# A perceiver block's loop over context pairs in turns of two pairs, with another fill

### What is the reference?

```python
xn, ln = layernorm(ctx) * g + b, layernorm(latents) * g + b
q = ln @ Wq.T
kv = concat([xn @ Wkv.T, ln @ Wlkv.T])          # 12544 context rows, then 128 own rows
k, v = kv[..., :256], kv[..., 256:]
q, k, v = heads(q), heads(k), heads(v)          # 4 heads of 64
attn = softmax(where(mask, (rmsnorm(q) * SCALE) @ rmsnorm(k).T, -big))
x = x + (attn @ v) @ Wo.T + bo
x = x + top1_experts(layernorm(x))              # 8 experts, 256 -> 512 -> 256
x = x + top2_experts(layernorm(x))              # 8 experts, the same sizes
```

### What does the change do?

A turn of each engine's loop now works on two pairs. On TensorE the scores of two pairs stand one behind the other. For that the scores have four banks instead of two and the turned keys two buffers; the turned keys no longer have a bank of their own but share that of the keys. The latents' own keys are turned and scored in the drain instead of the fill. The fill loads the first context rows ahead of the weights and the key weights apart from the value weights, handles the first pairs ahead of the query's work, and puts extra transposes (`stay_warm`) between TensorE's waits. The code of the expert blocks stays.

```diff
-        bank = [psum(f"bank{i}", [P, 512]) for i in range(5)]
-        s_banks = psum("s_banks", [P, 2, 512])
-        bank += [s_banks[:, 0], s_banks[:, 1], psum("bank7", [P, 512])]
+        bank = [psum(f"bank{i}", [P, 512]) for i in range(4)]
+        s_banks = psum("s_banks", [P, 4, 512])
+        bank += [s_banks[:, k] for k in range(4)]
...
-        kT = sb("kT", [P, 2, 2, P])
+        kT = sb("kT", [P, 2, 2, 2, P])
...
-        XT_BANK, K_BANK, KT_BANK = bank[2], bank[3], bank[4]
-        OWN_BANK = [bank[7], bank[0]]
+        XT_BANK, K_BANK = bank[2], bank[3]
+        OWN_BANK = [K_BANK, XT_BANK]
...
         def _(sp):
             sp.dma_start(x_nat[:], t["x"][0]).then_inc(x_nat_loaded, 16)
-            sp.dma_start(wkvT[:], ...)
-            sp.dma_start(wlkvT[:], ...)
...
+            load(0, 0)
+            for name, part in (("wkT", slice(0, DL)), ("wvT", slice(DL, 2 * DL))):
+                sp.dma_start(wkvT[:, :, part], ...).then_inc(w_loaded[name], 16)
+            load(1, 1)
+            sp.dma_start(wlkvT[:], ...)
+            for i in range(2, RING):
                 load(i, i)
...
-            def step(s, r):
-                rows_rstd(s + 3, r + 3)
-                keys_rstd(s, r)
-                keys_normed(s, r)
+            def two_pairs(p, r):
+                rows_rstd(p + 1, r + 1)
+                keys_rstd(p - 1, r - 1)
+                keys_normed(p - 1, r - 1)
+                rows_rstd(p + 2, r + 2)
+                keys_rstd(p, r)
+                keys_normed(p, r)
 
...
-            def step(s, r):
-                high_probs(s - 3, r - 3, 0)
-                high_probs(s - 3, r - 3, 1)
-                keys_squared(s, r)
-                rows_T(s + 1, r + 1)
-                keys_copied(s, r)
-                high_rows(s + 2, r + 2)
-                exponential(s - 2, r - 2, 0)
-                exponential(s - 2, r - 2, 1)
-                keys_T(s - 1, r - 1)
+            def two_pairs(p, r):
+                rows_T(p, r)
+                high_probs(p - 4, r - 4, 1)
+                keys_T(p - 2, r - 2)
+                exponential(p - 3, r - 3, 0)
+                high_rows(p + 1, r + 1)
+                high_probs(p - 3, r - 3, 0)
+                keys_squared(p, r)
+                exponential(p - 3, r - 3, 1)
+                keys_copied(p, r)
+                rows_T(p + 1, r + 1)
+                high_probs(p - 3, r - 3, 1)
+                keys_T(p - 1, r - 1)
+                high_rows(p + 2, r + 2)
+                exponential(p - 2, r - 2, 0)
+                high_probs(p - 2, r - 2, 0)
+                exponential(p - 2, r - 2, 1)
+                keys_squared(p + 1, r + 1)
+                keys_copied(p + 1, r + 1)
+
...
-            def step(s, r):
-                if not isinstance(s, int):
-                    dve.wait_ge(x_stats_ready, s + 4)
-                low_probs(s - 3, r - 3, 0)
-                low_probs(s - 3, r - 3, 1)
-                rows_variance(s + 3, r + 3)
-                keys_summed(s, r)
-                low_rows_T(s + 1, r + 1)
-                keys_mean(s, r)
-                low_rows(s + 2, r + 2)
-                rows_stats(s + 4, r + 4)
-                rows_normed(s + 3, r + 3)
+            def two_pairs(p, r):
+                low_probs(p - 4, r - 4, 0)
+                low_rows_T(p, r)
+                rows_normed(p + 1, r + 1)
+                keys_mean(p - 1, r - 1)
+                low_probs(p - 4, r - 4, 1)
+                rows_stats(p + 2, r + 2)
+                low_rows(p + 1, r + 1)
+                if not isinstance(p, int):
+                    dve.wait_ge(x_stats_ready, p + 3)
+                low_probs(p - 3, r - 3, 0)
+                rows_variance(p + 2, r + 2)
+                keys_summed(p, r)
+                rows_normed(p + 2, r + 2)
+                low_probs(p - 3, r - 3, 1)
+                keys_mean(p, r)
+                low_rows_T(p + 1, r + 1)
+                rows_stats(p + 3, r + 3)
+                if not isinstance(p, int):
+                    dve.wait_ge(x_stats_ready, p + 4)
+                low_rows(p + 2, r + 2)
+                rows_variance(p + 3, r + 3)
+                keys_summed(p + 1, r + 1)
+
...
             def keys(i, r):
                 if 0 <= r < NP:
                     pe.wait_ge(xT_ready, i + 1)
                     wait_count(pe, k_in_sbuf, i)
+                    wait_count(pe, kT_ready, i - 1)
...
             def keys_T(i, r):
                 if 0 <= r < NP:
                     pe.wait_ge(kn_ready, i + 1)
                     wait_count(pe, kT_ready, i)
+                    pe.wait_ge(k_in_sbuf, i + 2 if r + 2 < NP else NP)
                     for j in range(2):
                         for c in range(2):
-                            last = turn(KT_BANK[:, (2 * j + c) * P:(2 * j + c + 1) * P], kn[:, j, c])
+                            last = turn(K_BANK[:, (2 * j + c) * P:(2 * j + c + 1) * P], kn[:, j, c])
...
             def scores(i, r):
                 if 0 <= r < NP:
                     pe.wait_ge(kT_ready, i + 1)
-                    wait_count(pe, probs_ready, 2 * i)
+                    wait_count(pe, probs_ready, 2 * (i - 1))
...
-            def step(s, r):
-                keys(s, r)
-                rows_T(s + 1, r + 1)
-                scores(s - 2, r - 2)
-                values(s - 3, r - 3, 0)
-                keys_T(s - 1, r - 1)
-                values(s - 3, r - 3, 1)
+            def two_pairs(p, r):
+                keys_T(p - 2, r - 2)
+                values(p - 4, r - 4, 0)
+                keys(p, r)
+                values(p - 4, r - 4, 1)
+                rows_T(p + 1, r + 1)
+                values(p - 3, r - 3, 0)
+                keys_T(p - 1, r - 1)
+                scores(p - 2, r - 2)
+                scores(p - 1, r - 1)
+                keys(p + 1, r + 1)
+                rows_T(p + 2, r + 2)
+                values(p - 3, r - 3, 1)
+
+            def drain(p):
+                keys_T(p - 2, p - 2)
+                pe.wait_ge(own_k_normed, 1)
+                pe.wait_ge(xT_split, NP)
+                for c in range(2):
+                    last = turn(XT_BANK[:, c * P:(c + 1) * P], own_k[:, c * P:(c + 1) * P])
+                last.then_inc(own_kT_in_psum, 1)
+                values(p - 4, p - 4, 0)
+                values(p - 4, p - 4, 1)
+                values(p - 3, p - 3, 0)
+                keys_T(p - 1, p - 1)
+                scores(p - 2, p - 2)
+                scores(p - 1, p - 1)
+                values(p - 3, p - 3, 1)
+                pe.wait_ge(own_kT_ready, 1)
+                head_scores(OWN_BANK, own_kT).then_inc(own_scores, 1)
+                for d in (2, 1):
+                    for j in range(2):
+                        values(p - d, p - d, j)
 
...
+            def stay_warm(n):
+
+                for _ in range(n):
+                    turn(bank[6][:, 0:P], ident[:])
+
+            pe.wait_ge(last_gain_ready, 1)
+            pe.wait_ge(w_loaded["wkT"], 16)
+            taken_off(bank[5][:, 0:DL], bank[6][:, 0:DL], slice(0, DL)).then_inc(taken_off_in_psum, 1)
+            pe.wait_ge(w_loaded["wvT"], 16)
+            taken_off(bank[0][:, DL:2 * DL], bank[1][:, DL:2 * DL], slice(DL, 2 * DL)).then_inc(taken_off_v_in_psum, 1)
+            rows_T(0, 0)
             pe.wait_ge(lat_ready, 1)
             for c in range(CL):
                 last = turn(bank[0][:, c * P:(c + 1) * P], lat[1][:, c * P:(c + 1) * P])
             last.then_inc(latT_in_psum, 1)
-
-            pe.wait_ge(gain_ready, 1)
-            pe.matmul(bank[4][:, 0:DH], q_gain[:, 0:1].broadcast_to([P, P]), ident[:, 0:DH],
-                      start=True, stop=True).then_inc(gain_in_psum, 1)
-            pe.wait_ge(w_loaded["wkvT"], 16)
-            pe.wait_ge(last_gain_ready, 1)
-            pe.matmul(bank[5][:], g_last, wkvT[0:CX, 1], start=True, stop=True)
-            pe.matmul(bank[6][:], b_one[:, 0], wkvT[:, 0], start=True, stop=False)
-            pe.matmul(bank[6][:], b_one[0:CX, 1], wkvT[0:CX, 1], start=False, stop=True).then_inc(taken_off_in_psum, 1)
-
+            stay_warm(6)
+            pe.wait_ge(prep_done, 1)
+            keys(0, 0)
             pe.wait_ge(latT_ready, 1)
             pe.wait_ge(w_loaded["wqT"], 16)
             for c in range(CL):
                 last = pe.matmul(bank[1][:, 0:DL], latT[:, c], wqT[:, c], start=(c == 0), stop=(c == CL - 1))
             last.then_inc(qkv_in_psum, 1)
-            rows_T(0, 0)
+            rows_T(1, 1)
             pe.wait_ge(w_loaded["wlkvT"], 16)
             for c in range(CL):
-                last = pe.matmul(bank[7][:], latT[:, c], wlkvT[:, c], start=(c == 0), stop=(c == CL - 1))
+                last = pe.matmul(bank[4][:], latT[:, c], wlkvT[:, c], start=(c == 0), stop=(c == CL - 1))
             last.then_inc(qkv_in_psum, 1)
-
-
-            pe.wait_ge(prep_done, 1)
-            keys(0, 0)
-            rows_T(1, 1)
             keys(1, 1)
-            pe.wait_ge(qk_normed, 1)
```

(242 more changed lines are left out.)

102 lines of the change are left out of this document (46 added, 56 removed).

### What did one profiled run look like?

One profiled execution on the slowest core, in us unless ns is written; L12 is line 12 of the kernel. 1 busy time (PEld: TensorE's weight loads), 2 busy tenths in 40 slices (PEclk: granted clock), 3 DMA queues, 4 the chain that ended last, 5 costly groups with the idle time before them and its releaser, 6 DMA issues.

```text
span 373.0 us, 8889 instructions
## 1 busy us (share of the span) xinstructions
PE 361.2 (97%) x2760; PEld 313.6 (84%) x2760; DVE 280.7 (75%) x798; ACT 289.8 (78%) x553; POOL 224.4 (60%) x183
## 2 busy tenths in 40 slices
PE   7869999999999999999999999999999998999997
PEld 6457888888888888888888888888888788998996
DVE  5999988988888889889888888898874324344754
ACT  1549888889888888888898888888887743884874
POOL 2577767566576575575665665765754241668375
PEclk9989999999999999999999999999999999999999
DMA  8445544334544234544201101100000000000000
GB/s 274 158 140 171 157 156 135 105 99 130 155 152 134 65 117 151 155 134 119 78 21 42 42 21 42 37 26 24 0 2 1 2 0 3 2 0 2 1 2 14
DMA packets 21322, 28.61 MB, mean 77 GB/s; under 512 B 1443, under 2 KB 16692, under 8 KB 21300
## 3 DMA queue, kind: packets, MB, share of 16 engines
q1 hardware_dynamic: 20432, 27.73, 24.1%
q10 hardware_dynamic: 868, 0.61, 0.5%
HBM read 28.20 MB, written 0.13 MB: 76 GB/s over the span
## 4 chain that ended last, share of the span: by engine, by line
PE 92%; DVE 3%; DMA 2%; issue 1%; ACT 1%; SPq 0%; POOL 0%; DVEq 0%; ACTq 0%
PE bank L866 15%; PE s_banks L883 15%; PE bank L845 13%; PE bank L902 9%; PE bank L1018 6%; PE bank L906 6%; PE bank L904 6%; PE bank L907 6%; PE bank L903 6%; PE s_banks L1007 4%; PE bank L1007 4%; DMA x_in<-in_ctx 2%; DVE x_stats L614 1%; PE bank L976 0%; PE bank L942 0%
## 5 line engine op out<-in xcount | busy, mean ns | idle before, releaser
L668 DVE TENSOR_TENSOR e_lo<-e_f,e_hi 128x512 fp32r<-128x512 f32 x98 | 85.4, 907 | 42.3 <-ACT e_hi L491 30.6
L384 POOL TENSOR_TENSOR k_rs<-k_ms,minus_half 128x8 f32<-128x8 f32 x49 | 90.8, 1853 | 23.1 <-DVE k_ms L662 23.1
L378 POOL TENSOR_TENSOR x_rstd<-x_var,minus_half 128x2 f32<-128x2 f32 x49 | 34.4, 703 | 71.4 <-DVE x_var L625 71.2
L491 ACT ACTIVATE e_hi<-e_f 128x512 fp32r<-128x512 f32 x98 | 61.5, 629 | 5.6 <-PE bank L907 1.0
L484 ACT ACTIVATE e_f<-s_banks,bias 128x512 f32<-128x512 f32 x98 | 62.7, 704 | 1.9 <-PE s_banks L883 1.9
L883 PE MATMUL s_banks<-q,kT 64*128 64x128 f32 x784 | 57.9, 288 | 0.0
L391 POOL TENSOR_TENSOR kn<-k_sb,k_rs 128x512 f32<-128x512 f32 x49 | 53.6, 1095 | 6.5
L883 PEld LDWEIGHTS s_banks<-q,kT 64*128 64x128 f32 x784 | 48.4, 190 | 8.8 <-issue 8.6
L866 PE MATMUL bank<-wk_hi,xT 128*128 128x256 f32 x196 | 51.4, 284 | 1.6 <-ACT k_sb L470 0.9
L866 PE MATMUL bank<-wk_lo,xT 128*128 128x256 f32 x196 | 50.9, 281 | 0.0
L902 PE MATMUL bank<-e_hi,x_hl 128*128 128x512 f32 x98 | 47.6, 485 | 0.0
(11 more groups left out here) (172 smaller groups left out, 756.2 us busy)
## 6 DMA issues: line engine op xcount, KB each, us to landing
x_in<-in_ctx SPq DMA_DIRECT2D x49, 192.0 KB, 2.4
w<-in_L_attn_W SPq DMA_DIRECT2D x8, 1024.0 KB, 5.9
w<-in_L_ffn_W SPq DMA_DIRECT2D x8, 1024.0 KB, 6.0
w<-in_wkvT SPq DMA_DIRECT2D x1, 512.0 KB, 4.7
w<-in_wlkvT SPq DMA_DIRECT2D x1, 512.0 KB, 5.8
w<-in_wqT ACTq DMA_DIRECT2D x1, 256.0 KB, 4.9
woT<-in_woT ACTq DMA_DIRECT2D x1, 256.0 KB, 6.2
x_nat<-in_x SPq DMA_DIRECT2D x1, 128.0 KB, 2.4
```

Source lines behind the costliest of these rows:

```text
L384: gp.tensor_tensor(k_rs[:], k_ms[:], minus_half[:, 0:2 * H], ALU.pow).then_inc(k_rs_ready, 1)
L491: act.activation(e_hi[:, j], e_f32[:, j], ACT.Copy).then_inc(e_hi_ready, 1)
L668: dve.tensor_tensor(e_lo[:, j], e_f32[:, j], e_hi[:, j].bitcast(F32), ALU.subtract).then_inc(e_split, 1)
```

### How long did it take before?

| | us |
|---|---|
| median of 3 runs | 374.82 (374.36 to 375.34) |
| the profiled execution's own time | 374.79 |
| its span | 373.0 |
| TensorE busy | 361.2 (97%) |
| VectorE busy | 280.7 (75%) |
| ScalarE busy | 289.8 (78%) |
| GpSimd busy | 224.4 (60%) |

### What did the forecast say?

The prediction took TensorE to bound the loop and VectorE the fill. From 374.8 us it took 7 us for the loop (8.3 less 1.3 for stalls) and 3.5 us for the fill: 364.3 us, range 358.5 to 371.5.

### Faster or slower?

| | before | after |
|---|---|---|
| median, us | 375.08 (374.36 to 375.69) | 363.28 (362.63 to 364.01) |
| the profiled execution's own time, us | 374.79 | 362.63 |
| its span, us | 373.0 | 360.8 |

What follows compares the result with a forecast made beforehand.

Steps and rivals of the forecast that it cites:

- TensorE bounds the loop, and only a shorter sequence of its own gains: Loop: TensorE is busy 60.00 of 60 us at 5.69 us a pair, so only shortening its own sequence saves time.
- Half of 0.20 us for leaving the 64-row products and 0.17 us for entering them, 0.19 us a pair, 8.3 us in the loop: Loop, at the scores: joining two blocks halves each pair's entry and exit cost, 8.3 us over some 45 pairs.
- 1.3 us taken off for stalls that remain: Loop: an allowance of 1.3 us for remaining stalls, which lowered the gain expected there from 8.3 to 7 us.
- 3.5 us from the fill, out of TensorE's idle time and the lower clock: Fill: 3.5 us estimated from TensorE's idle 2.3 us, the clock's loss at 0.83, and some of the window before.
- the step's reading that VectorE bounds the fill: Fill: VectorE is the bound, busy 8.98 of 10 us against TensorE's 7.74.
- VectorE and ScalarE fit, because 4.9 us a pair is less than 5.5: Loop: the other engines' busy time of about 4.9 us a pair fits in the new pair time of 5.5 us.
- The strongest way to the other side, stalls at the bank that keys and turned keys share: Loop: turned keys waiting for the shared bank stall TensorE 0.35 us a pair, giving 378 us; slower was given 0.10.
- 0.6 us of slack a pair: Loop: VectorE and ScalarE have only this much slack a pair, named within the strongest way to the other side.

### Why was the prediction right, and where its reasons were not?

The prediction was 364.3 us, faster, and 363.28 us was measured. The main cause of the 11.8 us is that two blocks of scores now stand one behind the other on TensorE: the way into and out of their 64-row products is paid once for two pairs. With the two blocks parted again and nothing else changed the kernel took 371.98 us, 8.7 us more. The second cause is the fill, which starts with the first context rows: with the loads back in their old order it took 366.80 us, 3.5 us more. The two add up to 12.2 us, 0.4 more than the gain.

- **TensorE bounds the loop, and only a shorter sequence of its own gains.** Right. Before and after it is busy 60.00 of 60 us in the middle of the loop, and two pairs take 10.96 us instead of 11.36. The Trainium skill says in "TensorEngine Tiling (Array Packing)", Key Properties, that changing the tiling mode drains TensorE. By that rule each change costs once per block of scores; the trace agrees, with 1.99 us for two joined blocks against 1.09 us for each single one.
- **Half of 0.20 us for leaving the 64-row products and 0.17 us for entering them, 0.19 us a pair, 8.3 us in the loop.** Right in mechanism and size: a block costs 0.39 us beyond its own work, and 0.20 us a pair came off (0.40 a turn, 22 turns, 8.8 us by the traces; 8.7 us by the run with the blocks parted).
- **1.3 us taken off for stalls that remain.** This term was wrong: there were none. In the loop from 60 to 240 us TensorE is busy without a gap. With 8.3 in place of 7 us the sum would have been 363.0 us.
- **3.5 us from the fill, out of TensorE's idle time and the lower clock.** The size held, its reasons in the main did not, so that the two agree is in part luck. The last value product ends 12.2 us earlier than before, and less the 8.8 of the loop that leaves 3.4 us for fill and drain together. The prediction counted the extra transposes between TensorE's waits among the means. Without all 14 of them the kernel took 363.24 us, no difference, and the granted clock stayed at 1.00. What carried the fill was the early load, another of the means named: VectorE started on its first context rows at 5.0 us, and with the old order of the loads at 8.4, for 3.5 us in the kernel's time, which fits the step's reading that VectorE bounds the fill. The rest gave nothing that shows on balance. The kernel with the old order of the loads kept the whole new fill otherwise, and a granted clock of 1.00 where the kernel before had 0.83 between 20 and 30 us, but it was only 8.5 us faster than the kernel before (366.80 against 375.33), and the joined scores account for 8.7. What the lower clock of the old fill had cost by itself (a granted clock of 0.52 over 3.5 us, so nearly all of it at the lower level, 1.2 GHz) was not measured.
- **VectorE and ScalarE fit, because 4.9 us a pair is less than 5.5.** They did fit in the changed kernel, but the reason does not carry it, and the outcome hid that. Sums of busy time do not show that an order fits. With VectorE's same work put in a plain order, twice one pair's sequence, the kernel took 387.66 us, 24.4 us more than the changed kernel and 12.3 us more than the kernel before (375.33 beside it), and TensorE waited once a turn for a low part of the probabilities. 13.9 of the 24.4 us came from GpSimd: while its product of 128x512 ran (1.04 us), VectorE's product of two tiles in SBUF lasted 1.31 us instead of 0.68. With GpSimd's product cut to a quarter of its columns (which changes the output) the plain order took 373.8 us; the same cut in the changed kernel gave 362.74 us, 0.5 us less. The other 10.5 us of the plain order stayed; in its trace the low part stands behind the keys' sum, which waits for ScalarE's squares, but that was not tried by itself. So the new VectorE order is not where the gain comes from: with it kept and the scores parted, 8.7 of the 11.8 us were gone. It is what lets the paired scores keep theirs. What VectorE's old order would have cost beside them was not tried.
- **The strongest way to the other side, stalls at the bank that keys and turned keys share.** It did not happen: TensorE's line shows no such wait between 60 and 240 us. The danger that the runs show lay with VectorE's order, which the prediction touched only as 0.6 us of slack a pair.

On the hold, the Trainium skill says in "SBUF — State Buffer", Who interferes with whom, that a VectorE instruction with two inputs in SBUF contends with a GpSimd instruction that reads SBUF, that the port pair they share is an exclusive lock, and that issue order decides who blocks. The trace agrees: the low part that started 0.28 us into the product ended 0.55 us behind the product's end, close to the 0.68 us that it takes alone.

### What carries over to other kernels?

On a TensorE that never idles, look for products whose neighbours differ in the rows of the array that they use: in this kernel each such block cost 0.4 us at its two ends, and putting two of them together was worth 8.7 us over 22 turns. Then lay out the other engines in time, not in sums: the same VectorE work in another order cost 24 us, and 13.9 of them through a GpSimd instruction that ran at the wrong moment. In a fill, first bring what the longest chain starts with.

### What did the runs show of the hardware that was not expected?

The hold between the two engines works both ways. In the plain order GpSimd's two-column power behind the product (x_rstd, from 125.14 to 126.28 us) took 1.14 us where it takes 0.70 otherwise, while VectorE's held low part ran to 125.73: it too ended 0.55 us behind the other. The hold was there in the kernel before as well, once a pair, and cost nothing, as TensorE did not wait for it. Its two low parts in a row take 1.87 us here, where two take 1.36 otherwise:

```profile
121.75 1.04 POOL L391 TENSOR_TENSOR kn<-k_sb,k_rs 128x512 f32<-128x512 f32 x1
...
122.07 1.87 DVE L668 TENSOR_TENSOR e_lo<-e_f,e_hi 128x512 fp32r<-128x512 f32 x2 [0.65 <-ACT e_hi L491]
```

In the changed kernel's loop the product holds no low part up, which is why their mean fell from 907 to 687 ns.

TensorE's granted clock fell in the old fill and not in the new one. In the old fill it was 0.52 for 3.5 us, after gaps of 0.92 and 1.29 us on TensorE:

```profile
21.98 0.66 PE L845 MATMUL bank<-ident,kn 128*128 128x128 f32 x4 [0.92 <-POOL kn L391]
23.92 0.33 PE L845 MATMUL bank<-ident,xh 128*128 128x128 f32 x1 [1.29 <-DVE x_hl L643]
```

```profile
24.00:27.50 3.50, 3.50 (x28) 3.09 (x28) 3.43 (x12) 1.53 (x3) 2.84 (x3) 0.52 0.91 289
```

In the new fill without the extra transposes it stayed at 1.00, though TensorE had a gap of 1.32 us that ended at 20.09 us and one of 0.78 us that ended at 22.14. What makes the difference is not shown.
